# Four state layers of a graph network: the sum over columns taken in two sides of 15 and 10 blocks

### What is the reference?

```python
deg = segment_sum(ones, col, n); dinv = where(deg > 0, rsqrt(maximum(deg, 1)), 0)
norm = dinv[row] * dinv[col]
Weff, Asym = _pairwise_weight(Wp), A - A.T
h = relu(x @ Wi.T + bi)
for _ in range(4):
    out = h @ Weff.T
    agg = segment_sum(norm[:, None] * out[row], col, num_segments=n)
    delta = agg - relu(h @ Asym.T)
    h = h + relu(tanh(delta))
```

### Which lines change?

The 25 blocks of columns are cut into two sides, blocks 0 to 14 (1920 columns, PSUM banks 0 to 3) and blocks 15 to 24 (1280 columns, banks 4 to 6). Each sum runs over all 25 row blocks once for each side. When a side is summed, VectorE and ScalarE compute its change of state while TensorE sums the other side. A side's next messages and reaction are placed between groups of five row blocks of the other side's sum. The counts are loaded by sides, the same bytes in twice as many transfers of 480 and 320 KB. The f16 parts of the messages get a second buffer (`hp_odd`) for every second layer. The first four groups of each sum are unrolled; before, only the first was.

```diff
@@ -56,7 +56,26 @@
 QK_RUNS = ((0, 3), (3, 2), (5, 1))
 KQK = sum(count for _, count in QK_RUNS) * HD
 MASKED = -1e30
-HALVES = (slice(0, 3 * BANK), slice(3 * BANK, NP))
+RING = 5
+FIRST = 3 * RING
+SIDES = ((0, FIRST, 0), (FIRST, NB, 4 * BANK))
+SIDE_RINGS = (FIRST // RING, (NB - FIRST) // RING)
+assert FIRST * P <= 4 * BANK and (NB - FIRST) * P <= 3 * BANK
+
+
+def side_at(side):
+    return slice(SIDES[side][0] * P, SIDES[side][1] * P)
+
+
+def side_psum(side):
+    return slice(SIDES[side][2], SIDES[side][2] + (SIDES[side][1] - SIDES[side][0]) * P)
+
+
+def side_chunks(side):
+    at, to = side_at(side), SIDES[side][2]
+    return [(c, to + c - at.start, min(BANK, at.stop - c)) for c in range(at.start, at.stop, BANK)]
+
+
 SC = 5
 GNN_LAYERS = 4
 NORM = 11.4
@@ -273,6 +291,9 @@
         at[0] = tables_at
         c_full = sb("c_full", [P, 3, SC, CW], f32)
         assert at[0] <= tables_end
+        at[0] = tables_at
+        hp_odd = sb("hp_odd", [P, 2, NP], f16)
+        assert at[0] <= tables_end
         at[0] = z_at
         m_rows = sb("m_rows", [HQ * 3, NP], bf16)
         at[0] = y_at
@@ -350,6 +371,10 @@
                 before = nc.s_assert_within(eng.snap((done_pairs - first) & 65535), PAIR0 - NPAIR, PAIR0 + NWIN * NPAIR)
             return first, end, before
 
+        def node_bank(side, b):
+
+            return (b % 4 if side == 0 else 4 + b % 3) * BANK
+
         def slot_again(n, slots, j, u):
 
 
@@ -544,8 +571,25 @@
             stage_end("sp", sp, None)
 
             stage_start("sp", sp)
-            for q in range(3, 3 + GNN_LAYERS):
-                load_counts(q, ct_parts)
+            def load_side(n, side):
+
+                def five(i):
+                    for r in range(RING):
+                        if isinstance(i, int):
+                            hold("sp", sp, c_loaded[r], steps_sp * (16 * (n + 3)))
+                            hold("sp", sp, S["c_used"], steps_sp * (RING * ((n + 2) if n else 3)) + (r + 1))
+                        else:
+                            hold("sp", sp, S["c_used"], steps_sp * (RING * (n + 3)) + i * RING + (r + 1))
+                        sp.dma_start(c_ring[:, r, side_at(side)],
+                                     ct_parts[ds(i * (RING * P) + r * P, P), side_at(side)]).then_inc(c_loaded[r], 16)
+
+                five(0)
+                with sp.Fori(1, steps_sp) as i:
+                    five(i)
+
+            for k in range(GNN_LAYERS):
+                for side in range(2):
+                    load_side(2 * k + side, side)
             stage_end("sp", sp, None)
 
             stage_start("sp", sp)
@@ -957,14 +1001,29 @@
 
             stage_start("act", act)
             act.wait_ge(S["map_psum"], 3)
-            a.activation(hT[:, :], psum[:, 0:NP], ACT.Relu, bias=V["v_bi"][:, 0:1]).then_inc(S["map_taken"], 1)
+            a.activation(hT[:, side_at(0)], psum[:, side_psum(0)], ACT.Relu, bias=V["v_bi"][:, 0:1]
+                         ).then_inc(S["map_taken"], 1)
+            act.wait_ge(S["map_psum"], 4)
+            a.activation(hT[:, side_at(1)], psum[:, side_psum(1)], ACT.Relu, bias=V["v_bi"][:, 0:1]
+                         ).then_inc(S["map_taken"], 1)
+
+            def next_messages(k, side):
+                for b in range(SIDES[side][0], SIDES[side][1]):
+                    act.wait_ge(S["node_psum"], (1 + k) * NB + b + 1)
+                    o = node_bank(side, b)
+                    a.activation(hn[:, b * P:(b + 1) * P], psum[:, o:o + P], ACT.Copy, scale=nd[:, b, 2:3]
+                                 ).then_inc(S["node_taken"], 1)
+                act.wait_ge(S["map_psum"], 2 * k + side + 5)
+                a.activation(y[:, side_at(side)], psum[:, side_psum(side)], ACT.Relu).then_inc(S["map_taken"], 1)
+
+            next_messages(0, 0)
+            next_messages(0, 1)
             for k in range(GNN_LAYERS):
-                messages(1 + k, P, ((hn, 2),))
-                act.wait_ge(S["map_psum"], k + 4)
-                a.activation(y[:, :], psum[:, 0:NP], ACT.Relu).then_inc(S["map_taken"], 1)
-                for n, half in enumerate(HALVES):
-                    act.wait_ge(S["delta_ready"], 2 * k + n + 1)
-                    a.activation(z[:, half], z[:, half], ACT.Tanh).then_inc(S["tanh_ready"], 1)
+                for side in range(2):
+                    act.wait_ge(S["delta_ready"], 2 * k + side + 1)
+                    a.activation(z[:, side_at(side)], z[:, side_at(side)], ACT.Tanh).then_inc(S["tanh_ready"], 1)
+                    if k + 1 < GNN_LAYERS:
+                        next_messages(k + 1, side)
             norm_act(act)
             stage_end("act", act, None)
 
@@ -1380,18 +1439,31 @@
 
             do(v.tensor_tensor(W["WAT"][:, :], W["WAT"][:, :], W["WA"][:, :], ALU.subtract))
             dve.sem_inc(S["dve_features"], 1)
+
+            def split_side(k, side):
+                to = (hp, hp_odd)[k % 2]
+                for b in range(SIDES[side][0], SIDES[side][1], RING):
+                    dve.wait_ge(S["node_taken"], (1 + k) * NB + b + RING)
+                    at = slice(b * P, (b + RING) * P)
+                    do(v.tensor_copy(to[:, 0, at], hn[:, at]))
+                    v.tensor_tensor(to[:, 1, at], hn[:, at], to[:, 0, at], ALU.subtract).then_inc(S["h_parts"], 1)
+
+            split_side(0, 0)
+            split_side(0, 1)
             for k in range(GNN_LAYERS):
-                split_messages(hn, (1 + k) * NB)
-                dve.wait_ge(S["agg_sum"], 3 + k)
-                for half in HALVES:
-                    do(v.scalar_tensor_tensor(z[:, half], psum[:, half], scale_down[:, 1:2].bitcast(f32), q2[:, half],
-                                              ALU.mult, ALU.mult))
-                    do(v.tensor_tensor(z[:, half], z[:, half], y[:, half], ALU.subtract))
+                for side in range(2):
+                    at = side_at(side)
+                    dve.wait_ge(S["agg_sum"], 3 + 2 * k + side)
+                    do(v.scalar_tensor_tensor(z[:, at], psum[:, side_psum(side)], scale_down[:, 1:2].bitcast(f32),
+                                              q2[:, at], ALU.mult, ALU.mult))
+                    dve.wait_ge(S["map_taken"], 2 * k + side + 3)
+                    do(v.tensor_tensor(z[:, at], z[:, at], y[:, at], ALU.subtract))
                     dve.sem_inc(S["delta_ready"], 1)
-                for n, half in enumerate(HALVES):
-                    dve.wait_ge(S["tanh_ready"], 2 * k + n + 1)
-                    do(v.scalar_tensor_tensor(hT[:, half], z[:, half], 0.0, hT[:, half], ALU.max, ALU.add))
+                    dve.wait_ge(S["tanh_ready"], 2 * k + side + 1)
+                    do(v.scalar_tensor_tensor(hT[:, at], z[:, at], 0.0, hT[:, at], ALU.max, ALU.add))
                     dve.sem_inc(S["hT_next"], 1)
+                    if k + 1 < GNN_LAYERS:
+                        split_side(k + 1, side)
             do(v.tensor_tensor(y[:, :], hT[:, :], x[:, :], ALU.add))
             norm_dve(dve)
             stage_start("dve", dve)
@@ -1740,16 +1809,60 @@
 
 
             stage_start("pe", pe)
-            feature_rows(W["WiT"], x, S["map_psum"])
-            pe.wait_ge(S["map_taken"], 1)
+            def side_rows(weights, features, side):
+                for c, o, w in side_chunks(side):
+                    last = t.matmul(psum[:, o:o + w], weights[:, :], features[:, c:c + w], start=True, stop=True)
+                last.then_inc(S["map_psum"], 1)
+
+            def message_rows(k, side):
+
+                pe.wait_ge(S["map_taken"] if k == 0 else S["hT_next"], 2 * max(k - 1, 0) + side + 1)
+                kept = 4 if side == 0 else 3
+                for b in range(SIDES[side][0], SIDES[side][1]):
+                    after(pe, S["node_taken"], (1 + k) * NB + b + 1 - kept if b >= SIDES[side][0] + kept else 0)
+                    o = node_bank(side, b)
+                    t.matmul(psum[:, o:o + P], hT[:, b * P:(b + 1) * P], weff[:, :], start=True, stop=True
+                             ).then_inc(S["node_psum"], 1)
+
+            def reaction_rows(k, side):
+                pe.wait_ge(S["node_taken"], (1 + k) * NB + SIDES[side][1])
+                after(pe, S["dve_features"], 3)
+                side_rows(W["WAT"], hT, side)
+
+            def sum_side(k, side, between):
+
+                n, parts_k = 2 * k + side, (hp, hp_odd)[k % 2]
+                pe.wait_ge(S["map_taken"], n + 3)
+
+                def five(i):
+                    known = isinstance(i, int)
+                    pe.wait_ge(S["h_parts"], H_PARTS0 + k * (NB // RING) + (i + 1 if known else NB // RING))
+                    for r in range(RING):
+                        pe.wait_ge(c_loaded[r], steps_pe * (16 * (n + 3)) + (i * 16 + 16))
+                        first = i * (RING * P) + r * P if known else (i % RING) * (RING * P) + r * P
+                        new = known and i == 0 and r == 0
+                        for m in range(2):
```

(34 more changed lines are left out.)

### Where does the old version spend its time?

The page is one execution under the profiler, slowest core; times in us unless marked ns, Lnnn a source line. Parts: engine busy times, 40 slices in busy tenths (PEclk is TensorE's granted clock), DMA queues, the critical chain, the costliest instruction groups (busy, mean ns, idle before and its releaser), DMA issues. The chain is left out here.

```text
span 4628.7 us, 86087 instructions
## 1 busy us (share of the span) xinstructions
PE 3516.9 (76%) x20357; PEld 1697.5 (37%) x20358; DVE 2857.5 (62%) x3797; ACT 1414.9 (31%) x1952; POOL 1073.9 (23%) x1131
## 2 busy tenths in 40 slices
PE   3566666635589978888797887499989969979984
PEld 2222222212244446666644444333322223332222
DVE  6577876727444445554202112399989969989993
ACT  1012333410022222222101111022168842218880
POOL 3666764567644402211000000100000000000000
PEclk8778987866799999999798999699989989989996
DMA  2234554544699976665482665321124341113431
GB/s 62 92 129 151 175 189 174 190 151 147 239 351 359 357 236 200 189 174 169 143 276 86 229 230 173 93 78 57 35 90 134 118 112 57 57 41 108 130 101 25
DMA packets 370114, 706.52 MB, mean 153 GB/s; under 512 B 134041, under 2 KB 221208, under 8 KB 369780
## 3 DMA queue, kind: packets, MB, share of 16 engines
q1 hardware_dynamic: 226138, 366.26, 24.6%
q10 hardware_dynamic: 118818, 287.94, 17.8%
q0 software_dynamic: 25088, 51.43, 4.3%
HBM read 459.94 MB, written 220.82 MB: 147 GB/s over the span
## 5 line engine op out<-in xcount | busy, mean ns | idle before, releaser
L672 POOL DMA_INDIRECT gat<-a_table,gidx x784 | 864.8, 1103 | 438.1 <-issue 205.3
L1430 DVE CUSTOM_DVE_ANT_0 masked<-psum,mask 128x1784 bf16<-128x1784 f32 (+1 forms) x400 | 689.5, 1784 | 96.3 <-ACT mask L988 74.5
L1519 PE MATMUL psum<-one_src,one_dst 128*128 x1968 | 475.6, 378 | 356.2 <-issue 201.5
L1466 DVE SCALAR_TENSOR_TENSOR pw<-ex,c_full 128x1564 f32<-128x1564 f32 x400 | 680.8, 1780 | 49.4 <-ACT ex L1015 30.6
L1015 ACT ACTIVATE ex<-psum 128x782 f32<-128x782 f32 x800 | 610.0, 826 | 77.6 <-PE psum L1800 58.4
L1176 DVE TENSOR_SCALAR one_src<-iota_sub,src_low 128x800 f16 x984 | 381.7, 428 | 279.5 <-issue 136.9
L1775 PE MATMUL psum<-qp,kp 96*128 96x446 bf16 (+1 forms) x1400 | 345.7, 364 | 130.6 <-DVE mx L1430 62.3
L1519 PEld LDWEIGHTS psum<-one_src,one_dst 128*128 x1968 | 198.4, 105 | 616.5 <-issue 545.0
L1571 PE MATMUL psum<-c_ring,hp 128*128 128x512 bf16 (+1 forms) x2100 | 410.0, 358 | 18.7 <-ACT y L964 12.0
L1780 PE MATMUL psum<-qp,kp 96*128 96x448 bf16 x1600 | 381.4, 362 | 0.0
L1809 PE MATMUL psum<-pw,vaug 128*32 128x391 f32 x3200 | 348.8, 508 | 30.1 <-DVE pw L1466 9.8
(11 more groups left out here) (336 smaller groups left out, 3619.4 us busy)
## 6 DMA issues: line engine op xcount, KB each, us to landing
c_ring<-ct_parts SPq DMA_DIRECT2D x125, 800.0 KB
c_full<-c_whole SPq DMA_DIRECT2D x80, 977.5 KB, 5.1
a_edges<-gat SPq DMA_DIRECT2D x196, 256.0 KB
a_in<-a_edges ACTq DMA_DIRECT2D x98, 512.0 KB
r_edges<-r ACTq DMA_DIRECT2D x98, 512.0 KB
r_in<-r_edges ACTq DMA_DIRECT2D x98, 512.0 KB, 3.7
c_whole<-c_sum ACTq DMA_DIRECT2D x100, 400.0 KB
mask<-ct_parts SPq DMA_DIRECT2D x50, 800.0 KB, 4.4
```

The lines of the kernel that those rows point to most:

```text
L672: g.indirect_dma_start(gat[:, s, 2 * k * P:2 * (k + 1) * P], None, a_table, bass.IndirectOffsetOnAxis(ap=gidx[:, s, k:k + 1], axis=0)).the ...
L1430: v.tensor_tensor_reduce(out=masked[:, n % 2, 0:count * width].rearrange("p (c t) -> p c t", c=count), in0=psum[:, first * BANK:(first + c ...
L1466: v.scalar_tensor_tensor(pw[:, step_slot(k), :].rearrange("p (h t) -> p h t", h=HQ), ex[:, step_slot(k), :].rearrange("p (h t) -> p h t", ...
L1519: last = t.matmul(bank(2 * k + half, n), one_dst[:, ds(slot, 1), s, :].rearrange("p o n -> p (o n)"), one_src[:, ds(slot, 1), s, half * HA ...
```

### How long did it take before?

| | before |
|---|---|
| median of 3 runs | 4495.02 us (4483.24 to 4495.08) |
| span of the profiled execution | 4628.7 us |
| TensorE busy | 3516.9 us, 76% of the span |
| VectorE busy | 2857.5 us, 62% |
| ScalarE busy | 1414.9 us, 31% |
| counts `c_ring<-ct_parts` | 125 transfers of 800 KB |
| stage of the state layers in the trace | 2496.92 to 2892.4 us |

### Did it help?

The edit saved 1.0% of the run time.

| | before | after |
|---|---|---|
| median of 4 runs | 4495.05 us | 4443.4 us |
| ratio to before, 95% interval | | 0.9898 (0.9878 to 0.9918) |
| span of the profiled execution | 4628.7 us | 4440.7 us |
| state layers in the trace, first matmul of `x` with `WiT` to the end of the last update of `hT` | 395.4 us | 341.2 us |
| trace behind the state layers | 1736.4 us | 1736.2 us |

By the medians the kernel became 51.7 us faster, 1.15%. By the ratio it is 46 us, 1.02%, and the interval allows 37 to 55 us. The traces put the whole gain into the state layers, 54.2 us, at the upper end of that interval, and what follows them is unchanged. The profiled execution of before was 134 us longer than its timed runs.

A forecast was written before the change was run, and what follows sets the result against it. TensorE was taken as the bound. 3 x 13.8 + 3 (first layer) + 5 (last) = 49 us, less 3 us for new waits, gives 46 us, so 4449 us, 8 in 10 between 4432 and 4475 us.

The forecast's parts named there:

- The waits: Between layers: 9.75 + 3.01 + 0.55 = 13.3 us leaves TensorE's path at each of three boundaries.
- new waits: At the seams between the sides' sums: 3 us taken off the forecast gain.
- The tail: Last layer: gains about 5 us, as only the small side's change of state stays behind the sums.
- The clock: At the sums behind the gaps: with TensorE never idle, their slow start goes, 0.5 us each.
- slow start: At the start of each sum behind a gap: should go with TensorE never idle, put at 0.5 us each.
- ScalarE's evictions pace the messages: Messages between layers: ScalarE's evictions set their pace wherever they stand, so their 9.04 us stay on TensorE's path.
- The risk of the transfers: Loads of counts: smaller transfers reach only 200 GB/s, 410 instead of 395 us, time 4510 us; slower by over 0.3%: 0.05.

The follow-up runs named there:

- the norm by sides: Changed kernel with the residual and first half of the layer norm behind the last state layer taken by sides, side 0's beside side 1's last sum; 4440.0 us, ratio 0.9860.

### Why was the prediction right, and which term was mis-sized?

**The main cause.** The change made the kernel 51.7 us faster by the medians (4495.05 to 4443.4 us; ratio 0.9898, 0.9878 to 0.9918) because TensorE, the bound of the state layers, no longer waits for VectorE and ScalarE. Its waits there fell from 46.5 to 6.5 us, and the state layers from 395.4 to 341.2 us in the trace. With the sides, loads and buffers kept but the overlap taken out, they took 393.5 us: the overlap is 52.3 of the 54.2 us, the finer pieces 1.9 us.

**The sum in the trace.** 54.2 us = 40.0 us of waits gone + 5.7 us less behind the last sum (only the small side's change of state, 6.0 instead of 11.7 us) + 8.5 us that are left over, less of TensorE's own time.

**The waits: right.** Between two layers the kernel before waited 13.3 us for the change of state and for evictions. The prediction took that off three times, 3 us off the first layer, and put 3 us back for new waits where one side's sum meets the next, 40 us in all. Measured: 40.0 us. The new waits were 0.35 us where a side's sum ends, 2.5 us in all, and 0.7 us for counts.

**The tail: right.** 5 us were predicted, 5.7 us measured.

**The clock: right in direction, mis-sized and put in the wrong place.** The prediction gave 1.5 us to the clock, as a slow start of 0.5 us of each of three sums. It held that ScalarE's evictions pace the messages, so that they would still take 9.04 us a layer. The sums behind the gaps had no slow start: they took 67.71 us in the kernel before, and 67.71 us again with matmuls of no use put into TensorE's waits. The loss was in the messages. They ran at a granted clock of 0.66 of 2.4 GHz, so in part at 1.2 GHz, and took 9.04 us; in the changed kernel they took 7.1 us. The kernel before with the matmuls of no use, nothing else changed, ran them at 1.00, and its state layers became 8.65 us shorter: 7.1 us in the messages of four layers (34.9 to 27.8 us), 1.5 us in the sum of the first. That is the size that the term should have had. Against the 54.2 us of the trace the forecast of 46 us was 8.2 us short, and this term is 7.0 us of it (8.5 instead of 1.5 us). The timed runs are too coarse to show it: 4449 us was predicted, 4443.4 us measured, and the ratio alone would give 46 us.

The Trainium skill, page TensorE: Matmul & The Clock Gate, section HAM oscillation — how this bites in real kernels, describes such a loss: a wait between groups of matmuls lets the clock fall, and each group starts slowly. The trace agrees: the messages took 9.04 us behind a wait of 9.75 us, 6.61 us behind the same wait filled; the sum after them lost nothing.

**The risk of the transfers: rightly small, but nearer than judged.** The prediction allowed the smaller transfers to fall to 200 GB/s and make the kernel slower, at small odds (0.05 for slower). They kept 253 GB/s on average and TensorE waited 0.7 us for them; the kernel before with its loads split in the same places took 395.5 us for the state layers, no more than unsplit. But the step after that costs: with each side's block in two transfers of half the columns the layers took 350.2 us, in two transfers to the lower and the upper 64 partitions 382.8 us, 41.6 us more, about three quarters of the change's gain in the trace.

**What the prediction didn't see.** The place of messages and reactions inside the other side's sum matters as well. With a side's reaction put right behind its messages, and side 0's both between two sums, the change of state still overlapped, the state layers took 354.0 us, 12.8 us more. Some 9 us of that are waits of TensorE for ScalarE to take the last message and the reaction out.

### What carries over to other kernels?

Where one engine is the bound and an elementwise step stands between two of its passes, cut the pass by output columns and let one side's step run beside the other side's pass; put the small products that need an eviction between groups of the long pass, not at its ends. Value such a gap at more than its waits: the messages behind the gap ran 1.9 us a layer faster when TensorE came to them at the high clock. Cutting the loads along was free here at 480 and 320 KB over all partitions, and cost 9 us at half of that; look at the rate while busy before cutting again.

### What did the runs show of the hardware?

- A TensorE that the trace shows busy without a pause can still lose its clock. Behind 30 f32 matmuls of one column each, 3.41 us inside a sum that ran at 1.00, the granted clock was 0.76 over the next 7 us, and a group of 30 matmuls took 7.25 instead of 5.57 us. Of two executions of that kernel with matmuls of no use in the norms' waits as well, one shows 0.66 and 8.37 us behind these matmuls, the other 1.00 and 5.57 us.
- Matmuls of no use in waits paid: 8.65 us in the state layers of the kernel before; in the norms, together with the norm by sides, 16 us of the whole program by the medians in a first pair of runs and 24 us in a second.
- A wait costs the work behind it: the messages of a layer, 50 f32 matmuls of 128 columns (two for each block), took 9.04 us at a granted clock of 0.66 and 6.61 us at 1.00, while the sum that followed took 67.71 us either way.
- Two transfers to partitions 0 to 63 and 64 to 127 moved 254 GB/s while busy, two to the even and the odd partitions 315 GB/s, and one to all 128 partitions 329 GB/s.
